# Row-tiled mask sums: every w1/w2 tile decoded on TensorE, w3 on VectorE

**Trace summary.** How to read it: one execution, slowest core, us unless ns; L and a number is a source line. 1 busy time by engine, 2 the same in 40 slices (tenths; PEclk the granted TensorE clock), 3 DMA queues, 4 the chain that set the end, 5 groups by cost and what they waited for, 6 DMA issues and landing times.

```text
span 209.3 us, 4643 instructions; the slowest of 8 cores (206.2 to 209.3 us)
## 1 busy us (share of the span) xinstructions
PE 200.7 (96%) x1712; PEld 152.5 (73%) x1712; DVE 193.1 (92%) x339; ACT 191.4 (91%) x374; POOL 24.8 (12%) x30
## 2 busy tenths in 40 slices
PE   7759999999999999999999999999999999999994
PEld 7659677547765684666856856657677998899994
DVE  1298979999999999999999999999999999999990
ACT  8089969999999999999999999999999999998941
POOL 1010004101021030030300200704000400000000
PEclk9967999999999999999999999999999999999999
DMA  4899515674997058893727616505000000000001
GB/s 113 257 270 358 210 41 196 276 268 61 329 330 296 0 160 346 233 337 130 281 98 295 257 54 191 211 3 200 0 3 0 3 2 3 0 2 0 3 0 53
DMA packets 7030, 30.71 MB, mean 147 GB/s; under 512 B 992, under 2 KB 1632, under 8 KB 4576
## 3 DMA queue, kind: packets, MB, share of 16 engines
q1 hardware_dynamic: 7008, 30.41, 43.0%
HBM read 30.15 MB, written 0.26 MB: 145 GB/s over the span
## 4 chain that ended last, share of the span: by engine, by line
PE 81%; ACT 10%; DMA 4%; DVE 2%; issue 2%; SPq 0%; ACTq 0%; DVEq 0%
PE code_ps L528 21%; PE proj_ps L572 13%; PE attn_ps L610 10%; PE turn_ps L508 4%; DMA kn_sb<-in_knw 4%; PE attn_ps L681 4%; ACT mask_counts L755 4%; PE proj_ps L666 3%; PE proj_ps L548 3%; PE s_ps L548 3%; PE s_ps L591 3%; PE turn_ps L666 3%; PE s_ps L666 3%; PE s_ps L603 3%; PE code_ps L532 2%; ACT chain_counts L766 2%
## 5 line engine op out<-in xcount | busy, mean ns | idle before, releaser
L528 PEld LDWEIGHTS code_ps<-ident_s,masks 128*128 128x128 f16 x960 | 57.9, 101 | 16.4 <-issue 11.3
L755 ACT ACTIVATE mask_counts<-w_nat 128x1024 int16<-128x1024 f32 (+1 forms) x63 | 63.7, 1050 | 2.2 <-DVE w_nat L946 2.0
L528 PE MATMUL code_ps<-ident_s,masks 128*128 128x128 f16 (+1 forms) x960 | 60.9, 223 | 4.0 <-DVE masks L956 4.0
L766 ACT ACTIVATE chain_counts<-w_nat 128x1024 int16<-128x1024 f32 (+2 forms) x56 | 55.8, 1026 | 0.0
L610 PE MATMUL attn_ps<-slab,ctx_sb 128*128 128x512 f32 x64 | 31.4, 600 | 0.0
L572 PE MATMUL proj_ps<-slab,xT 128*128 128x512 f32 x64 | 31.3, 596 | 0.0
L1211 POOL TENSOR_TENSOR rq<-ssq,minus_half 128x4 f32<-128x4 f32 x10 | 17.1, 1712 | 104.8 <-DVE ssq L1078 86.7
L963 DVE TENSOR_SCALAR masks<-mask_counts 128x1024 int16<-128x1024 int16 (+1 forms) x63 | 25.3, 410 | 0.3 <-PE code_ps L528 0.2
L926 DVE TENSOR_REDUCE safe<-w_nat 128x16 f32<-128x1024 f32 (+2 forms) x17 | 19.8, 1170 | 4.4 <-DMA w_nat<-in_wff 4.4
L1019 DVE SCALAR_TENSOR_TENSOR pos<-pos,term 128x1024 f32<-128x1024 f32 (+2 forms) x19 | 22.0, 1156 | 0.3 <-issue 0.3
L787 ACT ACTIVATE term<-chain_counts 128x1024 f32<-128x1024 int16 (+2 forms) x22 | 22.2, 1018 | 0.0
(11 more groups left out here) (100 smaller groups left out, 318.3 us busy)
## 6 DMA issues: line engine op xcount, KB each, us to landing
slab<-in_slabs SPq DMA_DIRECT2D x19, 1024.0 KB, 6.5
w_nat<-in_wff SPq DMA_DIRECT2D x13, 512.0 KB, 8.1
slab<-in_slabs SPq DMA_DIRECT2D x4, 256.0 KB, 10.0
w_nat<-in_wff SPq DMA_DIRECT2D x2, 480.0 KB, 10.7
w_nat<-in_wff SPq DMA_DIRECT2D x2, 384.0 KB, 7.9
ctx_sb<-in_ctxT SPq DMA_DIRECT2D x1, 256.0 KB, 9.9
x_sb<-in_x SPq DMA_DIRECT2D x1, 256.0 KB, 10.1
out<-slab SPq DMA_DIRECT2D x1, 256.0 KB, 2.0
```

The lines of the kernel that those rows point to most:

```text
L528: mm = pe.matmul(code_bank(a, h)[:, k * P:k * P + tile_rows(c)], mask[:, at:at + P], ident_s[:, s, 0:tile_rows(c)], start=(i == 0 and k == ...
L755: act.activation(to, w, ACT.Relu, bias=bias, scale=scale).then_inc(mask_counted, 1)
L766: act.activation(chain_counts[:, n % CHAIN_RING, 0:chunk_cols(c)], chunk_ap(c), ACT.Relu, bias=bias, scale=scale)\
```

**Timings so far.**

| of the kernel before | |
|---|---|
| median time of 3 runs | 211.74 us (209.45 to 212.78) |
| time of the profiled execution | 211.18 us |
| span of its slowest core (all: 206.2 to 209.3 us) | 209.3 us |
| mean granted TensorE clock, by core | 0.978 to 0.998 |
| PE matmuls, PE weight loads | 1712, 1712 |
| DMA: share of 16 engines (queue 1), moved | 43.0%, 30.71 MB |
| instruction queues q8 and q14 | 14 packets, 0.23 MB; 8 packets, 0.07 MB |
| chain that ended last: PE, ACT, DMA, DVE | 81%, 10%, 4%, 2% |

**Computes.**

```python
x = x + xattn(layernorm(x), ctx_4096, mask, ...)     # 32 heads of 128, 8 key/value heads, hidden 512
# feed-forward: D, H = 512, 1376; w1, w2: (H, D), w3: (D, H)
def nf4_quant_dequant(w):                            # blocks of 64 consecutive elements
    flat = w.reshape(-1, 64)
    absmax = max(abs(flat), axis=1)
    normalized = flat / where(absmax == 0, 1.0, absmax)
    idx = searchsorted((NF4_CODE[:-1] + NF4_CODE[1:]) * 0.5, normalized)   # 15 bounds, 16 codes
    return (NF4_CODE[idx] * absmax).reshape(w.shape)
h = silu(layernorm(x) @ dq(w1).T) * (layernorm(x) @ dq(w2).T)
x = x + h @ dq(w3).T
```

**Patch.**

- The mask lane holds all 11 w1/w2 tiles (8 of them and one w3 chunk of 768 columns before); the chain lane holds the 6 w3 chunks (3 w1/w2 tiles and 5 w3 chunks before). The w3 chunks are cut anew: 15, 15, 16, 16, 15 and 9 blocks of 64 columns.
- The sum of a w1/w2 mask is made in two row tiles: partitions 0 to 63 and 64 to 127 are contracted apart, each by matmuls that stream 64 columns into a PSUM bank of its own, issued in turn. A mask product takes 16 such matmuls in place of 8 that stream 128 columns.
- A PSUM bank then holds 64 rows of both w1 and w2, so `scale_w12` scales by half of the rows, and `gate_or_up` waits for both halves. The transposes of chain-lane w1/w2 tiles (`turn_w12`) are gone.
- ScalarE makes 13 terms of the chain (22 before).
- 21 products of the identity with itself, whose result is not used, are put in four places of TensorE's first work (`keep_busy`).
- All ticks and the order of loads are new.

```diff
-W3_BLOCKS = [15, 15, 16, 12, 16, 12]
+W3_BLOCKS = [15, 15, 16, 16, 15, 9]
-MASK_LANE = [0, 4, 6, 3, 5, 10, 2, 7, 14]
-CHAIN_LANE = [1, 12, 13, 8, 9, 11, 15, 16]
+MASK_LANE = [0, 4, 6, 1, 3, 5, 8, 10, 2, 9, 7]
+CHAIN_LANE = [12, 13, 11, 14, 15, 16]
+KEEP_BUSY = [12, 2, 3, 4]
...
 def add_mask(a, i):
...
-                    if c < TILES:
-                        for k in range(KT):
-                            at = (2 * k + h) * P
-                            for s in products:
-                                mm = pe.matmul(code_bank(a, h)[:, k * P:k * P + tile_rows(c)], mask[:, at:at + P], ident_s[:, s, 0:tile_rows(c)],
-                                               start=(i == 0 and k == 0), stop=(i == MASKS - 1 and k == KT - 1 and s == products[-1]))
...
+                    for t in range(2 * KT):
+                        for s in products:
+                            for h in range(2):
+                                lo, rows = h * HALF, half_rows(c, h)
+                                at = (2 * (t % KT) + t // KT) * P
+                                mm = pe.matmul(code_bank(a, h)[:, t * HALF:t * HALF + rows], mask[lo:lo + HALF, at:at + P],
+                                               ident_s[lo:lo + HALF, s, lo:lo + rows], start=(i == 0 and t == 0),
+                                               stop=(i == MASKS - 1 and t == 2 * KT - 1 and s == products[-1]))
+                                if h == 0 and i == MASKS - 1 and t == 2 * KT - 1 and s == products[-1]:
+                                    mm.then_inc(half_summed, 1)
...
-            def turn_w12(c, m):
...
+            def keep_busy(n):
+
+                for _ in range(KEEP_BUSY[n]):
+                    pe.matmul(attn_ps[:, 0:P], ident[:, :], ident[:, :], start=True, stop=True)
...
-            def scale_w12(c, m):
+            def scale_w12(c, h):
...
+                rows, lo = half_rows(c, h), h * HALF
+                summed = code_bank(a, h)[:, :].rearrange("p (m k n) -> p m k n", m=2, k=KT)[:, :, :, 0:rows]
+                scale = block_scale[:, SCALE_ORDER.index(c) % SCALE_RING, :, lo:lo + rows]
+                dve.tensor_tensor(w12T[:, :, :, c * P + lo:c * P + lo + rows], summed,
+                                  scale.unsqueeze(2).to_broadcast([P, 2, KT, rows]), ALU.mult).then_inc(w12_done, 1)
```

More of the change, by code:

```diff
@@ L30 @@
 BLK = 64
+HALF = 64
 CODE = np.array([-1.0, -0.6961928009986877, -0.5250730514526367, -0.39491748809814453,
@@ L168 @@
-AT = {
[L169 to L173, removed]
[3 rows of a table removed]
-    "chain": [[43, 54, 63, 83, 74, None, 99, 122, None, 129, 132, 137, 142, 152], [164, 149, 158, 210, 156, 228, 175,
[5 rows of a table removed]
[L183 to L245, removed]
@@ new lines @@
+LOADS = [('chunk', 0), ('chunk', 4), ('chunk', 12), ('x', 0), ('chunk', 6), ('ctx', 0), ('small', 0), ('first_slab',
+         1), ('first_slab', 0), ('first_slab', 3), ('first_slab', 2), ('slab', 1), ('chunk', 1), ('slab', 2),
+         ('chunk', 13), ('slab', 3), ('slab', 4), ('chunk', 3), ('chunk', 5), ('slab', 5), ('mask', 0), ('slab', 7),
+         ('chunk', 8), ('chunk', 10), ('slab', 6), ('chunk', 11), ('chunk', 2), ('slab', 8), ('slab', 9), ('slab',
+         10), ('chunk', 9), ('slab', 11), ('chunk', 14), ('chunk', 16), ('chunk', 15), ('slab', 13), ('slab', 12),
+         ('chunk', 7), ('slab', 14), ('slab', 16), ('slab', 15), ('slab', 17), ('slab', 18), ('slab', 19)]
@@ new lines @@
+AT = {
+    "absmax": [0, 106, 349, 189, 6, 193, 20, 473, 262, 372, 300, 294, 9, 138, 428, 419, 564],
+    "add_attention": [674],
+    "add_eps_k": [102, 132],
+    "add_eps_q": [207, 242, 290, 371, 427, 477, 557, 600],
+    "add_mask": [[15, 19, 21, 28, 33, 40, 43, 47], [55, 57, 59, 72, 76, 86, 88, 91], [105, 111, 113, 121, 136, 142,
[4 rows of a table added]
+    "chain": [[63, 77, 70, 84, 82, 110, 90, 133, None, 150, 156, 177, 183, 200, 227], [210, None, 229, 248, 237, 280,
[4 rows of a table added]
+    "copy_oT": [259, 303, 359, 431, 487, 562, 612, 655],
+    "copy_pT": [241, 295, 350, 413, 476, 545, 604, 649],
+    "copy_q": [195, 231, 296, 355, 408, 480, 548, 606],
+    "copy_qT": [204, 257, 306, 369, 432, 491, 563, 616],
+    "copy_v": [170, 182],
+    "count_chain": [[53, 62, 65, 74, 107, 126, 144], [178, 190, 209, 214, 261, 309, 338], [376, 380, 384, 435, 444,
+        493, 498], [533, 574, 598, 619, 665, 681, 690], [707, 710, 717, 726, 732, 739, 751], [754, 758, 762, 765, 776,
+        780, 783]],
+    "count_mask": [[8, 10, 12, 18, 22, 26, 34], [37, 42, 45, 49, 60, 69, 81], [85, 93, 97, 100, 109, 123, 134], [149,
[3 rows of a table added]
+    "down": [[742, 778, 782], [788, 791, 795], [799, 802, 804], [808, 810, 811]],
+    "exp": [226, 278, 333, 392, 454, 512, 583, 631],
+    "gate_or_up": [[[699, 702, 706, 709], [712, 720, 722, 725]], [[None, None, None, None, 727, 731, 733, 740], [None,
+        None, None, None, 746, 747, 750, 753]], [[None, None, None, None, None, None, None, None, 757, 760, 763],
+        [None, None, None, None, None, None, None, None, 766, 771, 775]]],
+    "hidden": [729, 770, 779],
+    "keep_busy": [14, 27, 39, 54],
+    "key_weight": [117],
+    "layer_norm": [[66, 73, 152], [678, 680, 689]],
+    "mask_of_one": [11, 46, 98, 160, 239, 308, 391, 467, 527, 599, 660],
+    "mask_of_pair": [[13, 17, 23, 31, 36, 38, 44], [48, 52, 56, 68, 75, 80, 87], [101, 103, 114, 128, 129, 143, 147],
[3 rows of a table added]
+    "max_scores": [223, 275, 325, 389, 450, 506, 578, 628],
+    "norm_dve": [4, 124, 499, 213, 32, 277, 61, 650, 345, 571, 403, 353, 41, 172, 490, 558, 704],
+    "norm_k": [120, 145],
+    "norm_p": [234, 284, 342, 401, 464, 522, 591, 640],
+    "one_over_sum": [233, 283, 341, 398, 462, 521, 590, 639],
+    "project": [[279, 281, 285, 293], [320, 322, 326, 331], [362, 368, 375, 381], [446, 452, 472, 475], [500, 503,
+        505, 509], [579, 584, 597, 602], [623, 626, 632, 647], [659, 662, 666, 671]],
+    "project_kv": [[64, 67, 78, 83], [92, 96, 99, 108], [125, 130, 139, 155], [158, 161, 168, 176]],
+    "queries": [[180, 185, 188, 191], [215, 218, 221, 228], [240, 246, 256, 260], [340, 344, 348, 351], [390, 394,
+        396, 402], [424, 429, 433, 443], [526, 531, 535, 539], [561, 565, 573, 576]],
+    "rmax": [2, 118, 410, 205, 30, 247, 50, 511, 329, 553, 382, 315, 25, 164, 484, 536, 667],
+    "root_k": [104, 135],
+    "root_q": [211, 245, 292, 374, 430, 479, 559, 603],
+    "root_x": [141, 683],
+    "safe": [1, 116, 364, 199, 24, 208, 35, 495, 286, 449, 370, 299, 16, 154, 471, 441, 567],
+    "scale_w12": [[51, 58], [243, 311], [607, 653], [330, 332], [94, 95], [393, 395], [159, 169], [723, 734], [482,
+        525], [664, 711], [538, 554]],
+    "scores": [212, 263, 312, 377, 436, 496, 570, 620],
+    "silu": [721, 743, 773],
+    "square_k": [89, 115],
+    "square_q": [198, 235, 268, 365, 418, 448, 551, 589],
+    "store_f": [7, 187, 581, 217, 79, 314, 131, 705, 416, 621, 474],
+    "store_k": [137, 162],
+    "store_w3": [[651, 686, 249], [397, 460, 447], [761, 777, 800], [792, 807, 809]],
+    "store_x": [175, 695],
+    "term_act": [[None, None, None, None, None, 140], [None, 222, None, None, None, None, 361], [None, None, None,
+        None, None, None, 572], [None, None, None, None, None, None, 713], [728, 735, None, None, 745, 749, 756],
+        [None, None, None, None, 785, 790, 794]],
+    "turn_f": [5, 179, 560, 206, 71, 266, 119, 697, 405, 613, 466],
+    "turn_k": [127, 148],
+    "turn_p": [238, 289, 346, 406, 468, 529, 596, 646],
+    "turn_q": [201, 250, 302, 367, 420, 486, 556, 611],
+    "turn_w3": [[629, 673, 236], [318, 451, 440], [737, 769, 797], [786, 805, 806]],
+    "turn_x": [166, 692],
+    "values": [252, 297, 354, 421, 481, 552, 608, 652],
+    "weigh_scores": [219, 267, 319, 383, 445, 502, 575, 625],
+    "widen": [3, 122, 470, 202, 29, 254, 112, 688, 301, 568, 437],
@@ L246 @@
     "norm_act": [],
+    "scale_dve": [],
 }
@@ L263 @@
 TICKS = sorted({t for times in AT.values() for t in times.values()})
-TURN_ORDER = sorted([("f", *key) for key in AT["turn_f"]] + [("w12", *key) for key in AT["turn_w12"]] +
-                    [("w3", *key) for key in AT["turn_w3"]], key=lambda turn: AT["turn_" + turn[0]][turn[1:]])
+TURN_ORDER = sorted([("f", *key) for key in AT["turn_f"]] + [("w3", *key) for key in AT["turn_w3"]],
+                    key=lambda turn: AT["turn_" + turn[0]][turn[1:]])
+assert all(c in MASK_LANE for c in range(TILES))
 WIDEN_ORDER = sorted(RANK["widen"], key=RANK["widen"].get)
@@ L421, in wait_sum_scaled, with wait_w12 @@
                 eng.wait_ge(scaled_dve, 1 + rank("scale_dve", a, half))
+        def wait_w12(eng, c):
+            for h in range(2):
+                eng.wait_ge(w12_done, 1 + rank("scale_w12", c, h))
         def wait_w3_scaled(eng, c):
@@ L461, in tile_rows, with half_rows @@
             return min(P, F - t * P)
+        def half_rows(t, h):
+            return min(HALF, tile_rows(t) - h * HALF)
         @block.sync
```

(76 more changed lines are left out.)

**Predicted.** Three nearly full engines were taken to bound the kernel, ScalarE, least relieved, carrying the end. Each loses about 9 to 14 us; new waits keep part, leaving 8 us off: 203.5 us, between 196 and 214.

**After the run.** The kernel now needs 1.3% more time.

The changed kernel took 213.21 us (median of 15 runs, 212.17 to 227.77); the kernel before, on the same chips, 212.43 us (median of 15, 209.45 to 215.87). The ratio is 1.0131, 95% interval 1.0088 to 1.0173: about 1.3% slower, where 4% faster was forecast. (Ratios leave out executions in which one die ran at a lower clock, or that lie over 1.5% above the fastest of their kernel, here one of these 15 and seven of the 15 before, while medians in us are of all.) The two medians alone stand at 1.004; by either figure the forecast gain did not come. The profiled execution took 212.58 us, its slowest core 210.7 us.

A forecast was written before the change was run, and what follows sets the result against it.

The forecast's parts named there:

- All three engines near full, so the end moves only as far as the least relieved of the three: Whole kernel: TensorE, VectorE, ScalarE busy 200.7, 193.1, 191.4 of 209.3 us; the least relieved, ScalarE, carries the end.
- VectorE 14 us less, ScalarE 9 us less: Chain and mask lanes: VectorE's work falls 14 us to 179 us busy, ScalarE's 9 us to 182 us.
- The count of terms: Terms: VectorE makes five fewer at 0.7 us, 3.5 us less; ScalarE 9 fewer at about 1 us, 9 us less.
- The two row tiles stream at once, a pair at 0.035 to 0.045 us: TensorE's mask sums: 1320 pairs of 64-column products, 46 to 59 us in all if both row tiles stream at once.
- The rival case: Mask sums: row tiles don't overlap, 2640 products need 77 us, 13 us more; slower by over 2% was given 0.20.
- about 220 us: Whole kernel: the time forecast if the two row tiles don't overlap and TensorE needs 13 us more.
- TensorE 7 to 20 us less: TensorE: wide products, w3 chunk sums and transposes go, 1320 pairs come; 7 to 20 us less work.
- held back somewhat by twice as many instructions: Mask sums on TensorE: the doubled instructions slow each pair somewhat, counted within its 0.035 to 0.045 us.
- New waits between lanes keep a part of the gain: Between lanes: new waits keep part of the 9 to 14 us each engine loses, leaving 8 us off the time.
- Idle products keep the clock up in the head, 2 us: Head of the kernel: idle products on TensorE keep the clock up, perhaps 2 us more gained.
- The sum of the removed work: Whole kernel: each engine loses about 9 to 14 us of work; after new waits, 8 us off the time.

**Why the prediction was wrong.**

The main cause of the outcome: TensorE ran out of instructions. They reach it by DMA in packets of 16 KB; 256 of them, one packet, are called a block here. Row tiles double the instructions of a mask sum, and a block that had lasted TensorE 10 to 19 us lasts 2.7 to 5.7 us in the two stretches in which every core stopped. The next packet stands behind the loads of weights and started up to 7.3 us after the block in front of it had begun. So each core of the changed kernel stood still for 6.1 to 10.1 us, mean 7.9 us: on every core in two stops of 2.1 to 3.9 us, and on six of the eight in one or two more of 1.0 to 2.6 us. The clock was at its lower level for 3.4 or 6.8 us behind most of the long ones. That took back the whole gain. In the same program with one slab load held and the first tile summed in wide products, the two cores that stopped for only 1.1 and 1.9 us took 199.4 and 200.5 us, against a mean of 206.2 us, and nowhere less than 205.0 us, on the cores of the kernel before on the same chip; the two cores that stopped for over 8 us took 206.5 us.

Point by point:

- All three engines near full, so the end moves only as far as the least relieved of the three. Borne out. With the row tiles alone put into the kernel before, TensorE's busy time fell from 200.7 to 189.3 us, VectorE's and ScalarE's stayed at 193 and 191 us, and the kernel took 212.15 us, 1.4% slower. A stop for instructions, 3.2 us on the mean core, and the low clock behind it are in that; without them 11 us of relief would have gained 3 us at most, by an estimate from that run.
- VectorE 14 us less, ScalarE 9 us less. Mechanism right, sizes near: 9 us (193.1 to 183.9) and 11 us (191.4 to 180.2). The count of terms was off on both: in the trace ScalarE makes 26 terms before, not 22 (four go straight into the sum of the positive ones), and 13 after, and VectorE 30 before and 29 after, one fewer and not five. That explains about 2 of the 5 us missing on VectorE.
- The two row tiles stream at once, a pair at 0.035 to 0.045 us. Right in kind and too dear: 160 products took 2.50 us, of which 0.19 us is the last one's own length, so 0.0145 us each and 0.029 us a pair, against (5.08 - 0.22)/87 = 0.056 us for a wide product before. The rival case, that they don't overlap, fell with it; its "about 220 us" was less than its own sum, as 13 us more on 211.7 us are 225 us. The Trainium skill, "TensorE: Matmul & The Clock Gate", section "Part 3: Packing small matmuls", says that matmuls in different row groups run concurrently in the array; the trace agrees, at 0.029 us a pair. With the row tiles undone in all tiles the kernel took 221.9 us.
- TensorE 7 to 20 us less. It was 4.3 us: 200.7 to 196.4 us. The mask sums themselves came out as forecast, at the low end: TensorE was busy with them for 46.9 us, 66.7 us before. The idle products, for which no cost was set down, took 6.2 us of it back. What else kept the busy time up was not traced, apart from products that ran at the lower clock. The stops, 8.2 us on that core, come on top of the busy time.
- A pair "held back somewhat by twice as many instructions", inside its price. This is the step that failed. The instructions don't cost an even share of every pair. They cost nothing until a block is used up before the next has come, and then 1 to 3.9 us at once. The faster pair made it worse: 256 instructions are 64 pairs, 1.9 us of pure mask sums. Nothing was set down for such stops, and they were 7.9 us on the mean core. The instruction counts were there to see, 1712 products before and 2640 for the masks alone after, and so was the time that a load takes, 6.5 us from issue to landing.
- New waits between lanes keep a part of the gain. The new waits came, and those that were traced to their cause came from TensorE's stops: when 1 MB of loading was moved behind one instruction packet, the stop of 3.1 us there was 0.4 us and the time fell by 1.0%, with lanes and order as they were.
- Idle products keep the clock up in the head, 2 us. Half seen: between 10 and 20 us the clock was 1.00 (0.66 before), but the stops at 16.4 and 24.7 us were followed by 3.4 us each at the lower clock, from 20.6 and 27.4 us. Without the products the kernel took 216.3 us, with stops in other places, so their own worth stays open.

The sum of the removed work was not far off: the two cores that hardly stopped were about 6 us below the mean core of the kernel before, where 8 us were forecast. What stays open is a kernel with no stop at all. The 199 us for it are a fit over 32 cores; the nearest traced thing is one core at 199.4 us with 1.1 us of stops.

**What to carry to other kernels.**

Count the instructions of an engine in its densest stretch, not over the kernel: when a block of 256 is used up in less time than a transfer of them takes with data in front of it (here 5.4 to 9.5 us from the start of the block before to going on), a faster way of computing stops the engine. Before instructions are made smaller and more, look which loads are issued about where the borders fall; a load that isn't needed soon can be held for some 3 us, which here brought 1.0% and moved part of the stops to later blocks on three of eight cores. And on several engines that are all near full, relieve them together: the row tiles alone made the kernel 1.4% slower, the new lanes and order with wide products 6% slower, and both together left the two cores that hardly stopped about 6 us below the mean core of the kernel before.

**What the runs showed of the hardware.**

- Products of 64 rows and 64 columns in two row tiles, issued in turn with a weight load each, run at 0.0145 us apiece, 0.029 us a pair. That is half of the 0.056 us of one wide product of 128 columns, so a pair costs about what 64 columns cost there, and the second product of it almost nothing.
- A 16 KB packet of instructions takes 0.9 us in most cases, and TensorE went on 1.3 to 1.6 us after it had landed. Where no data packets ran (block 3 of the changed kernel, core 7) it still started 2.0 us after the block before it had begun, and 3.6 us where a slab load was held back; with loads under way, up to 7.3 us after.
- Eight cores with the same instructions and equal spans within 1.6 us (218.4 to 220.0 us, the wide products) spread over 8.0 us (199.4 to 207.4 us) once such stops exist, here with the held slab and the wide first tile: which blocks are late differs from core to core, and a core's span from one execution to the next (204.1, 200.5 and 201.8 us on core 0).
